# Loading expert and row numbers into registers without the range check

### What does this kernel compute?

```python
x = x + _L0_xattn_ref(_layernorm(x), ctx, ...)      # x: 128 x 32 tokens of 128 numbers
x = x + _L0_attn_ref(_layernorm(x), ...)
x = x + _L0_ffn_ref(_layernorm(x), ...)             # 64 experts, 8 for each token
x = x + _L1_xattn_ref(_layernorm(x), ctx, ctx, ...)
x = x + _L1_attn_ref(_layernorm(x), ...)
x = x + _L1_ffn_ref(_layernorm(x), ...)             # attention, then 8 experts, 2 for each token

# _L0_ffn_ref, D = 128, F = 96
topk_w, topk_ids = jax.lax.top_k(softmax(x @ gate_w.T), 8)
g = jax.lax.ragged_dot(sorted_tokens, swapaxes(w_gate, 1, 2), group_sizes)
u = jax.lax.ragged_dot(sorted_tokens, swapaxes(w_up, 1, 2), group_sizes)
out = jax.lax.ragged_dot(silu(g) * u, swapaxes(w_down, 1, 2), group_sizes)

# the experts of _L1_ffn_ref, D = 128, DFF = 512, top 2 of 8
hid = relu(einsum('td,edf->etf', h, W1) + b1[:, None, :])
out_e = einsum('etf,efd->etd', hid, W2) + b2[:, None, :]
```

### What was edited?

`load_four` is told to leave the check out. One argument is added to the call; nothing else in the kernel is different.

```diff
 def load_four(nc, eng, row, at, top):
 
-    return nc.values_load_multi_w_load_instructions(row[:, at:at + 4], engines=(eng,), min_val=0, max_val=top)[1]
+    return nc.values_load_multi_w_load_instructions(row[:, at:at + 4], engines=(eng,), min_val=0, max_val=top,
+                                                     skip_runtime_bounds_check_because="the table is clamped when it is made")[1]
```

### Where does the old version spend its time?

How to read it: one execution, slowest core, us unless ns; L and a number is a source line. 1 busy time by engine, 2 the same in 40 slices (tenths; PEclk the granted TensorE clock), 3 DMA queues, 4 the chain that set the end, 5 groups by cost and what they waited for, 6 DMA issues and landing times. The chain is left out here.

```text
span 3683.7 us, 86886 instructions
## 1 busy us (share of the span) xinstructions
PE 2835.9 (77%) x28532; PEld 2227.1 (60%) x28532; DVE 2184.6 (59%) x5682; ACT 1541.0 (42%) x4437; POOL 1484.6 (40%) x2448
## 2 busy tenths in 40 slices
PE   7999999998772100799599999999999677772890
PEld 4666666666662100677477777777777565652670
DVE  4777676776557800455466767677675555656342
ACT  4666666664551000233244444444434555651340
POOL 1222222222225777000377777777773222226106
PEclk9999999998995555899799999999999799995895
DMA  2000000000003121455311101111110000003112
GB/s 82 23 18 17 23 17 17 23 17 7 1 0 146 54 90 50 115 143 142 96 37 34 34 28 33 34 34 34 33 34 7 1 0 1 1 4 120 54 52 71
DMA packets 158420, 159.15 MB, mean 43 GB/s; under 512 B 23456, under 2 KB 137376, under 8 KB 157472
## 3 DMA queue, kind: packets, MB, share of 16 engines
q1 hardware_dynamic: 83872, 89.23, 7.9%
q0 software_dynamic: 20480, 41.98, 3.8%
q10 hardware_dynamic: 53888, 25.70, 2.5%
HBM read 103.35 MB, written 53.48 MB: 43 GB/s over the span
## 5 line engine op out<-in xcount | busy, mean ns | idle before, releaser
L1660 POOL DMA_INDIRECT y_picked<-f_ys,idy x256 | 246.3, 962 | 361.0 <-POOLq L97 318.6
L1527 ACT ACTIVATE y_prob<-y_ps_s,y_mx 128x514 f32<-128x514 f32 x256 | 176.5, 689 | 451.6 <-DVE y_mx L1735 451.6
L82 POOL TENSOR_TENSOR x_px<-x_prob,consts 128x64 f32<-128x64 f32 x256 | 75.6, 295 | 561.7 <-ACT x_prob L861 561.7
L2112 POOL DMA_INDIRECT f_xs<-acc,f_idx x256 | 258.2, 1008 | 102.5 <-issue 83.3
L1341 PEld LDWEIGHTS y_ps_o<-y_v,y_pT 128*128 128x128 f32 x2048 | 249.2, 191 | 59.6 <-issue 42.0
L1341 PE MATMUL y_ps_o<-y_v,y_pT 128*128 128x64 f32 x2048 | 272.4, 276 | 10.9 <-DVE y_om L1828 9.6
L861 ACT ACTIVATE x_prob<-x_ps_s,x_mx 128x289 f32<-128x289 f32 x512 | 250.8, 496 | 47.0 <-DVE x_mx L1022 43.4
L1029 DVE COPY x_pT<-x_ps_t 128x512 f32<-128x512 f32 x256 | 177.1, 692 | 147.6 <-PE x_ps_t L649 143.7
L2310 PE MATMUL fe_ps_x<-consts,fe_xg 128*128 128x128 f32 x320 | 62.3, 276 | 208.8 <-DMA fe_xg<-f_xs 208.8
L1735 DVE TENSOR_REDUCE y_mx<-y_ps_s 128x1 f32<-128x514 f32 x256 | 176.0, 688 | 64.4 <-PE y_ps_s L1313 62.4
L1535 ACT ACTIVATE y_pT<-y_ps_t 128x512 f32<-128x512 f32 x256 | 152.9, 597 | 137.7 <-PE y_ps_t L1327 137.4
(11 more groups left out here) (489 smaller groups left out, 8269.7 us busy)
## 6 DMA issues: line engine op xcount, KB each, us to landing
fe_xg<-f_xs SPq DMA_DIRECT2D x320, 64.0 KB, 2.0
f_ys<-fe_yk ACTq DMA_DIRECT2D x160, 128.0 KB, 2.1
x_ctxT<-ctx_dram SPq DMA_DIRECT2D x32, 514.0 KB, 3.5
y_ctxT<-ctx_dram SPq DMA_DIRECT2D x32, 514.0 KB, 3.5
f_weights<-w_one_dram SPq DMA_DIRECT2D x1, 10240.0 KB, 27.9
ge_xg<-g_xs SPq DMA_DIRECT2D x72, 64.0 KB, 1.8
g_ys<-ge_yk ACTq DMA_DIRECT2D x72, 64.0 KB, 1.5
f_xs<-acc,f_idx POOLq DMA_INDIRECT x256, 2.2
```

Of the source, the lines that this page charges most:

```text
L1527: ins = act.activation(prob[:, p, :, :], ps_s[:, 2 * p:2 * p + 2, 0:M], ACT.Exp, bias=mx[:, p:p + 1], accum_out=den[:, s, b, p:p + 1])
L1660: pool.indirect_dma_start(out=picked[:, t % 2, k * D:(k + 1) * D], out_offset=None, in_=ys, in_offset=bass.IndirectOffsetOnAxis(ap=idy[:, ...
L2112: pool.indirect_dma_start(out=xs, out_offset=bass.IndirectOffsetOnAxis(ap=idx[:, t, k:k + 1], axis=0), in_=normed[:, t, :], in_offset=None ...
```

### How fast was the old version?

| | us |
|---|---|
| three runs | 3678.57, 3685.11, 3696.97 (median 3685.11) |
| the profiled execution's own time | 3685.48 |
| its span, first to last instruction | 3683.7 |
| `experts_one`, from its first load to its last store | about 1484.7 to 1795 of the span |
| `experts_two` | about 3419 to 3597 of the span |

### What was predicted before the run?

The prediction took PE, its sequencer delayed by checks, to bound `experts_one`, with SP near level, and an always busy PE to bound `experts_two`. 3685.5 - 50 - 2 - 2 = 3631.5, rounded to 3632 us; range 3618 to 3660.

### Did it help?

Change in run time: -1.6%.

The changed kernel takes 3626.89 us (median of 4 runs, 3624.48 to 3628.22), the kernel before in the same session 3686.38 (3678.57 to 3696.97). The ratio is 0.9835, with a 95% interval of 0.9820 to 0.9849: some 59 us less. The profiled execution took 3626.37 us. One later execution of the kernel before, beside e9, took 6882.88 us and is left out of e9's ratio.

What follows compares the result with a forecast made beforehand.

Steps and rivals of the forecast that it cites:

- PE in `experts_one`, 50 us: Without checks, PE's pace for two pairs in `experts_one` falls from 3.75 to 3.12 us; 79 x (3.75 - 3.12) = 50 us.
- the slow step behind a stall: PE's step after a late `turn_h` in `experts_one`: 1.64 us where 1.54 would do, the array fed just in time.
- That leaves 0.7 us, so I put no stall there.: At `turn_h` in `experts_one`: sequencer through at about 1603.3, array has products until 1604.01, so the load alone delays nothing.
- A: Prediction's theory: checks hold PE at 3.75 us, SP at 3.74, each for itself; sequencer's lead at `turn_h`, 0.7 us, decides.
- What the checks cost: On PE in `experts_one`, each check costs 148 + 18 ns, some 0.12 us between; four in 1.1 us, 0.66 counted as executing.
- SP: SP's sequencer in `experts_one`: own pace 3.74 us for four blocks, falling to 2.4, or 2.7 with 0.3 of long issues.
- The starts, 2 + 2 us: At the heads of `experts_one` and `experts_two`, SP's first transfer and PE's second transposes come sooner; 2 us each.
- The rest of `experts_two`, put at nothing: PE's 17 later calls and DVE's 18 in `experts_two` lie beside a PE never idle; gain put at nothing.
- The idle gaps alone: Rival: only the 25.5 us of PE's "issue" waits in `experts_one` and the starts come back; 3656 us, chance 0.10.
- SP's stalls: Rival in `experts_one`: stalls three times as often make SP's cycle 3.3 us and SP sets the pace; 3646 us, chance 0.08.
- The slower case: Rival: closer gathers meet ACT's stores, SP's cycle passes 3.75 us and PE waits for blocks; at 4.0, 3702 us, chance 0.03.
- The hidden checks: Rival: matmuls in PE's queue outlast the checks, so removing them gives only the starts; 3682 us, chance 0.06.

Runs made afterwards that it cites:

- e9: Changed kernel, but PE checks all four numbers in `experts_one`, two in the load's step and two in the next; 3670.13 us, ratio 0.9952.
- e10: Only PE in `experts_one` checks, all four where before; `down` always reads expert 0's weights, dropping four address instructions in two pairs; 3668.29 us, ratio 0.9959.
- e1: Kernel before, with the check left out on PE alone, SP and DVE keeping it; 3686.02 us, ratio 0.9979.
- e7: Changed kernel, but SP checks two of the four numbers of each load; 3642.02 us, ratio 0.9875.
- e4: Kernel before, with the check left out on PE and SP, DVE keeping its 18 in `experts_two`; 3634.12 us, ratio 0.9835.
- e5: Changed kernel, but PE checks two of the four numbers of each load; 3632.85 us, ratio 0.9851.
- e8: Changed kernel, also without the 72 checks on the counts that `dispatch` reads for its transfers; 3632.95 us, ratio 0.9851.

### Why was the prediction right?

The forecast was 3632 us, and the time 3626.89, inside the range of 3618 to 3660. By its steps:

**PE in `experts_one`, 50 us.** Right in mechanism: line 55 has only loads, `turn_h` no longer waits for "issue", and the slow step behind a stall is gone too, as the starts of the earlier trace rows had said and the idle time of the earlier trace rows had not; by e10 its 0.10 us comes of down's addresses. The size was short by the 0.04 allowed for small delays: there are none, the pace is 3.08 and not 3.12, and 79 x (3.75 - 3.08) = 53 us, the term's upper bound.

**"That leaves 0.7 us, so I put no stall there."** The conclusion held; the reason was half of it. The sequencer's lead at one place is not what decides, its work and the circle through `fe_xT` are. Both come to 2.48 without the checks, and the margin of 0.6 to the array's 3.08 happens to be about the 0.7 read at `turn_h`. That the conclusion held is in this part luck. e9, in which A and work differ, fell on the side of work. And the 0.8 us of slack that the prediction read for `fe_xT` is counted to when the array wants it; the sequencer stands for it sooner.

**What the checks cost.** The 0.12 us between the instructions of a check counted: at 0.166 each, four would be 0.66; the third and fourth cost 0.31 and 0.29. The Trainium skill, "Perfetto Trace Analysis", section "Sequencer-only Instruction (DRAIN, etc)", says that the profile shows only the execution of such an instruction, not what lies around it. The trace agrees as far as it goes: 0.05 us shown, a distance of 0.11 to 0.13, and nothing in it that says what fills the rest.

**SP.** "Without it, though, PE could not have gone under 3.74": e1 has 3.71. Its cycle of 2.4 is in the trace after (shortest 2.39), and some 0.2 of the 0.3 of long issues in e7. The slack of the other engines was there for the array: its waits name `fe_hid` once, 0.3 us, and `fe_hT` and `fe_xT` never.

**The starts, 2 + 2 us.** In `experts_one` 55.6 - 53.2 = 2.4 us remain for it and the end. In `experts_two`, PE's first `up` product begins 5.41 us behind the border before (3424.48 - 3419.07) and 3.55 after (3367.24 - 3363.69): 1.9.

**The rest of `experts_two`, put at nothing.** It gave 3.8 - 1.9 = 1.9 us between these two executions. How much of that is DVE's checks stays open: e4 says 1.2, and executions without any check there differ by 1.0. PE's busy time of 130 in 130 had been the reason to put nothing; as ends are modelled, a PE that reads as full may have had something to give, here 0.03 us a block.

**The sum.** 53.2 + 2.4 + 1.9 + 1.9 = 59.4 instead of 54.

**The rivals.** The idle gaps alone (3656) fell with the pace of 3.08. SP's stalls did not triple: its issues of `fe_xg` beyond 333 ns sum to 15.3 us in `experts_one`, where they summed to 15.4, and its pace follows PE's, with 25.3 us of waits for it. The slower case needed 1.35 us of stalls; transfers to `fe_xg` made PE wait for 0.9 us in the stage behind the start. The hidden checks fell in `experts_one`: each engine's own hid the other's, but nothing hid both. They are hidden where e5 and e8 put them, two on PE and 72 in `dispatch`.

### What carries over to other kernels?

When two engines run at the same pace, test a cut on both at once: here each alone gave 0.3% or less and both gave 1.65%. Add up an engine's sequencer instructions by the distance of their starts, not by their shown durations, and compare the sum for a loop's step with what the array takes for it; a check in the loop cost next to nothing below that and about 0.3 us above. And look where the sequencer is released by a semaphore, because work behind that point delays the array even when the sequencer has time to spare elsewhere.

### What was not expected of the hardware?

One range check of a register takes 0.28 us of PE's sequencer from start to start, 1.7 times what its two instructions show (0.166). Removing sequencer work bought little where a semaphore then held the sequencer: in e10 some 0.4 of the half microsecond of address instructions in two pairs became a wait for `fe_xT`, and 0.11 was gained. And three limits lay within 0.15 us of each other at 3.6 to 3.75 (SP's code with its long issues, PE's sequencer, the circle through DVE), none of them a busy engine in the page.
